# Turning six of eight chunks of a masked softmax through DRAM instead of four, with two raw tiles

## The edit

One chunk in four, not one in two, is turned by TensorE: chunks 0 and 4 of a tile. The other six of eight go through DRAM, in the lags 8 (VectorE's block transposes and the write), 9 (the read-back, one step behind the write of its own chunk), 13 (the high and the low part; 12 before) and 14 (`values`, as before). There are two raw tiles in place of one, each with a semaphore of its own, so that a read-back waits for the low part of the bounce two before. SyncE's stream is walked step by step like those of the other engines. In the last tile, which is turned by TensorE alone as before, the second pair of part buffers is laid over `q`, and `late` is ordered anew for one more pending bounced chunk.

```diff
+    TURN_EVERY = 4
+    PER_TILE = NC - NC // TURN_EVERY
     LAST = NT * NC
     LATE = LAST - NC
-    TURNS = LATE // 2
+    TURNS, BOUNCES = LATE // TURN_EVERY, LATE - LATE // TURN_EVERY
...
-    BY_PE, BY_DMA = 0, 1
-    PE_AV, DMA_FLIP, DMA_PARTS, DMA_AV = 10, 8, 12, 14
+    PE_AV, DMA_FLIP, DMA_BACK, DMA_PARTS, DMA_AV = 10, 8, 9, 13, 14
...
-        flip_raw = sb("flip_raw", [P, CH], F32)
+        flip_raw = sb("flip_raw", [P, 2, CH], F32)
...
-        z_back = sem("z_back")
+        z_back = [sem("z_back0"), sem("z_back1")]
...
-            return turned if i % 2 == 0 else flip[:, 1, :, :]
+            return turned if i % 2 == 0 else q[:, :, :, :].rearrange("p f h n -> p (f h n)")\
+                .rearrange("p (h n) -> p h n", h=2)
...
         def of_pe(s, back):
-            return (s - back) % 2 == BY_PE
-
-        def nth(k, s, back):
-
-            return PPB * k + (s - back) // 2
+            return (s - back) % TURN_EVERY == 0
+
+        def nth_turn(k, s, back):
+
+            return BODY // TURN_EVERY * k + (s - back) // TURN_EVERY
+
+        def nth_bounce(k, s, back):
+
+            a = s - back
+            return 2 * PER_TILE * k + a - (a + TURN_EVERY - 1) // TURN_EVERY
...
-            def bounce_out(k, j):
-
-                i = PPB * k + j
+            def bounce_out(k, s):
+
+                i = nth_bounce(k, s, DMA_FLIP)
+                at = nth_bounce(0, s, DMA_FLIP) % Z
                 sp.wait_ge(flipped, i + 1)
-                sp.dma_start(z_dram[j % Z, :, :], adj[:, 2 * j + 1, :]).then_inc(z_out[j % Z], 16)
-
-            def bounce_in(k, j, turnover):
-
-                i = PPB * k + j
-                if not is_static(k) or i >= 1:
-                    sp.wait_ge(flipped_lo, i)
-                sp.wait_ge(z_out[j % Z], 16 * (PPB // Z * k + j // Z + 1))
+                sp.dma_start(z_dram[at, :, :], adj[:, (s - DMA_FLIP) % BODY, :]).then_inc(z_out[at], 16)
+
+            def bounce_in(k, s):
+
+                i, at = nth_bounce(k, s, DMA_BACK), nth_bounce(0, s, DMA_BACK)
+                if not is_static(k) or i >= 2:
+                    sp.wait_ge(flipped_lo, i - 1)
+                sp.wait_ge(z_out[at % Z], 16 * (2 * PER_TILE // Z * k + at // Z) + 16)
                 for b in range(Q):
-                    if turnover and b == Q - 1:
-                        sp.wait_ge(out_sent[j // 4], 16 * k)
-                    sp.dma_start(flip_raw[b * B:(b + 1) * B, :].rearrange("k (a e) -> k a e", a=Q),
-                                 z_dram[j % Z, :, :].rearrange("(a k) (b e) -> b k a e", a=Q, b=Q)[b])\
-                        .then_inc(z_back, 16)
-
-            def eight(k, chunks=PPB):
-                for j in range(chunks):
-                    i = PPB * k + j
-                    later = not is_static(k) or k >= 1
-                    bounce_out(k, j)
-                    if not is_static(k) or 1 <= i < PAIRS - PPB + 1:
-                        sp.wait_ge(weighted, 2 * i)
-                        adj_load(i + PPB - 1, (j - 1) % PPB)
-                    bounce_in(k, j, later and j in (2, 6))
-                    if later and j in (2, 6):
-                        x1_load(2 * k + j // 4, j // 4)
-                    if later and j in (1, 5):
-                        store(2 * k - 2 + j // 4, j // 4)
...
+                    sp.dma_start(flip_raw[b * B:(b + 1) * B, at % 2, :].rearrange("k (a e) -> k a e", a=Q),
+                                 z_dram[at % Z, :, :].rearrange("(a k) (b e) -> b k a e", a=Q, b=Q)[b])\
+                        .then_inc(z_back[at % 2], 16)
+
+            def step(k, s):
+                u = s // NC
+                if not of_pe(s, DMA_FLIP) and live(k, s, DMA_FLIP):
+                    bounce_out(k, s)
+                if not of_pe(s, DMA_BACK) and live(k, s, DMA_BACK):
+                    bounce_in(k, s)
+                if s % 2 == 0 and live(k, s, DMA_BACK + 1):
+                    w = NC * k + (s - DMA_BACK - 1) // 2
+                    if not is_static(k) or w + NC < PAIRS:
+                        sp.wait_ge(weighted, 2 * w + 2)
+                        adj_load(w + NC, (s - DMA_BACK - 1) // 2 % NC)
+                if s % NC == 3 and of_tile(k, s, 3):
+                    store(2 * k + u - 3, 1 - u)
+                if s % NC == 5 and of_tile(k, s, 3):
+                    sp.wait_ge(out_sent[1 - u], 16 * (k - 1 + u))
+                    x1_load(2 * k + u - 1, 1 - u)
+
+            walk(sp, step)
+            bounce_in(NT // 2, 0)
...
                 if not of_pe(s, DMA_PARTS) and live(k, s, DMA_PARTS):
-                    i = nth(k, s, DMA_PARTS)
+                    i, at = nth_bounce(k, s, DMA_PARTS), nth_bounce(0, s, DMA_PARTS)
                     if not is_static(k) or i >= 2:
                         act.wait_ge(dma_av_done, i - 1)
-                    bounced_high(i, (s - DMA_PARTS) // 2 % 2)
+                    bounced_high(PER_TILE * k + at // 2, at % 2)
...
+            def bounced_high(turn, b):
+
+                act.wait_ge(z_back[b], 16 * Q * (turn + 1))
+                nc.scalar.activation(by_run(flip[:, b, HI, :]), raw_runs(b), ACT.Copy).then_inc(flipped_hi, 1)
...
-                    pe.wait_ge(flipped_lo, nth(k, s, DMA_AV) + 1)
-                    values(accP[a // NC], a % NC, flip[:, (s - DMA_AV) // 2 % 2, :, :]).then_inc(dma_av_done, 1)
+                    pe.wait_ge(flipped_lo, nth_bounce(k, s, DMA_AV) + 1)
+                    values(accP[a // NC], a % NC, flip[:, nth_bounce(0, s, DMA_AV) % 2, :, :]).then_inc(dma_av_done, 1)
...
             def late():
 
-                pe.wait_ge(turned_lo, TURNS)
-                values(accP[0], NC - 2, turned).then_inc(pe_av_done, 1)
-                bounced_values(LATE // 2 - 3, 1)
+                bounced_values(BOUNCES - 5, 2)
                 pe.wait_ge(masked, LAST)
                 late_turn(0)
+                bounced_values(BOUNCES - 4, 3)
                 late_turn(1)
                 late_values(0)
-                bounced_values(LATE // 2 - 2, 0)
+                bounced_values(BOUNCES - 3, 5)
                 late_turn(2)
                 late_values(1)
+                bounced_values(BOUNCES - 2, 6)
                 late_turn(3)
                 late_values(2)
-                bounced_values(LATE // 2 - 1, 0)
+                bounced_values(BOUNCES - 1, 7)
```

More of the change, by code:

```diff
@@ L722, in attention @@
     LATE = LAST - NC
-    TURNS = LATE // 2
+    TURNS, BOUNCES = LATE // TURN_EVERY, LATE - LATE // TURN_EVERY
     PAIRS = LAST // 2
-    PPB = BODY // 2
     Q = 4
@@ L810, in of_pe, with raw_runs @@
         def of_pe(s, back):
-            return (s - back) % 2 == BY_PE
-        def nth(k, s, back):
-            return PPB * k + (s - back) // 2
+            return (s - back) % TURN_EVERY == 0
[4 more added lines that the diff above has]
+            return 2 * PER_TILE * k + a - (a + TURN_EVERY - 1) // TURN_EVERY
         def by_run(part):
             return part.rearrange("p (g a r) -> p a g r", a=Q, g=Q)
-        def raw_runs():
-            return flip_raw[:, :].rearrange("p (a g r) -> p a g r", a=Q, g=Q)
+        def raw_runs(b):
+            return flip_raw[:, b, :].rearrange("p (a g r) -> p a g r", a=Q, g=Q)
         def of_tile(k, s, behind):
@@ L889, in _ @@
[L889 to L892, removed]
+                sp.dma_start(z_dram[at, :, :], adj[:, (s - DMA_FLIP) % BODY, :]).then_inc(z_out[at], 16)
[4 more added lines that the diff above has]
+                sp.wait_ge(z_out[at % Z], 16 * (2 * PER_TILE // Z * k + at // Z) + 16)
+                for b in range(Q):
+                    sp.dma_start(flip_raw[b * B:(b + 1) * B, at % 2, :].rearrange("k (a e) -> k a e", a=Q),
+                                 z_dram[at % Z, :, :].rearrange("(a k) (b e) -> b k a e", a=Q, b=Q)[b])\
+                        .then_inc(z_back[at % 2], 16)
@@ L926, in remainder @@
                 pool.wait_ge(flipped_hi, i + 1)
-                nc.gpsimd.tensor_tensor(by_run(flip[:, b, LO, :]), raw_runs(), by_run(flip[:, b, HI, :]).bitcast(F32),
+                nc.gpsimd.tensor_tensor(by_run(flip[:, b, LO, :]), raw_runs(b), by_run(flip[:, b, HI, :]).bitcast(F32),
                                         ALU.subtract).then_inc(flipped_lo, 1)
@@ L939, in step @@
                 if not of_pe(s, DMA_PARTS) and live(k, s, DMA_PARTS):
-                    remainder(nth(k, s, DMA_PARTS), (s - DMA_PARTS) // 2 % 2)
+                    remainder(nth_bounce(k, s, DMA_PARTS), nth_bounce(0, s, DMA_PARTS) % 2)
                 if live(k, s, -AHEAD):
@@ L948, in late @@
                 weight(*late_chunk(0)).then_inc(late_pool, 1)
+                remainder(BOUNCES - 4, 0)
                 deviation(NT - 3, 1)
                 weight(*late_chunk(2)).then_inc(late_pool, 1)
-                remainder(LATE // 2 - 2, 0)
+                remainder(BOUNCES - 3, 1)
                 weight(*late_chunk(4)).then_inc(late_pool, 1)
-                remainder(LATE // 2 - 1, 0)
+                remainder(BOUNCES - 2, 0)
```

(51 more changed lines are left out.)

## What the kernel has to compute

```python
def _L1_gnn_ref(x, S, W, U):          # x (4096, 256), S = adj (4096, 4096)
    S = S + jnp.eye(n, dtype=S.dtype)
    h = x @ W
    scores = h @ U @ h.T
    mask = S > 0
    scores = jnp.where(mask, scores, -jnp.inf)
    att = jax.nn.softmax(scores, axis=-1)
    att = att * mask.astype(att.dtype)
    S_tilde = S * att
    return S_tilde @ h

x = _layernorm(x + _L0_gnn_ref(x, adj, L0_gnn_W1, L0_gnn_W2), axis=-1)
x = _layernorm(x + _L1_gnn_ref(x, adj, L1_gnn_W, L1_gnn_U), axis=-1)
```

## Where the time went without the edit

| what | value |
|---|---|
| time, median of 3 | 1672.41 us (1672.4 to 1672.54) |
| profiled execution, its own time | 1673.26 us |
| its span | 1671.5 us |
| PE busy over the span | 98% |
| DVE, ACT, POOL busy over the span | 62%, 44%, 33% |
| GpSimd product with the adjacency (L922), one | 1347 ns, 252 of them |
| GpSimd low part of a bounced chunk (L927), one | 1306 ns, 124 of them |
| write of a bounced chunk to DRAM | 256.0 KB, lands 2.3 us after its issue, 124 of them |
| read-back of a bounced chunk | 4 issues of 64.0 KB, each lands after 2.0 us, 496 of them |
| adjacency load of two chunks | 512.0 KB, lands after 4.0 us, 128 of them |

### One profiled run, no edit

How to read it: one execution, slowest core, us unless ns; L and a number is a source line. 1 busy time by engine, 2 the same in 40 slices (tenths; PEclk the granted TensorE clock), 3 DMA queues, 4 the chain that set the end, 5 groups by cost and what they waited for, 6 DMA issues and landing times. The chain is left out here.

```text
span 1671.5 us, 28129 instructions
## 1 busy us (share of the span) xinstructions
PE 1640.1 (98%) x8288; PEld 1374.9 (82%) x8288; DVE 1028.5 (62%) x2482; ACT 731.6 (44%) x1438; POOL 543.4 (33%) x479
## 2 busy tenths in 40 slices
PE   8999999999999999999979999999999999999997
PEld 6888888888888888888868888888888888888876
DVE  5555454555566666566556776666766666766665
ACT  5554444455444444444324344344444344444343
POOL 0000000000000000000026666666676666666663
PEclk9999999999999999999999999999999999999999
DMA  7665555565556665566845555555555555555551
GB/s 284 221 199 191 181 198 178 188 200 190 203 187 217 217 211 191 201 222 218 295 146 169 165 184 184 172 178 186 177 175 183 176 175 182 185 174 178 182 171 54
DMA packets 173199, 317.06 MB, mean 190 GB/s; under 512 B 19040, under 2 KB 98912, under 8 KB 172256
## 3 DMA queue, kind: packets, MB, share of 16 engines
q1 hardware_dynamic: 166384, 300.75, 55.5%
q10 hardware_dynamic: 6768, 15.73, 2.5%
HBM read 263.98 MB, written 52.43 MB: 189 GB/s over the span
## 5 line engine op out<-in xcount | busy, mean ns | idle before, releaser
L421 DVE TENSOR_TENSOR adj_parts<-adj_raw,adj_parts 128x512 fp32r<-128x512 f32 x512 | 349.9, 692 | 315.3 <-ACT adj_parts L287 314.6
L287 ACT ACTIVATE adj_parts<-adj_raw 128x512 fp32r<-128x512 f32 x512 | 320.7, 631 | 392.9 <-PE aggP L552 390.0
L922 POOL TENSOR_TENSOR pm<-pm,adj 128x512 f32<-128x512 f32 x252 | 334.9, 1347 | 66.6 <-ACT pm L1007 60.5
L275 POOL TENSOR_TENSOR rstd<-veps,neg_half 128x1 f32<-128x1 f32 x32 | 18.0, 562 | 822.8 <-DVE veps L504 822.8
L1103 DVE CUSTOM_DVE_ANT_0 pm<-scoreP,bias 128x512 f32<-128x512 f32 x256 | 176.4, 689 | 169.0 <-PE scoreP L1213 166.2
L997 ACT ACTIVATE turned<-turn_att 128x512 fp32r<-128x512 f32 x124 | 74.3, 599 | 378.1 <-PE turn_att L1253 378.1
L927 POOL TENSOR_TENSOR flip_parts<-flip_raw,flip_parts 128x512 fp32r<-128x512 f32 x124 | 161.9, 1306 | 204.5 <-ACT flip_parts L1013 201.4
L1007 ACT ACTIVATE pm<-pm,nmax 128x512 f32<-128x512 f32 x256 | 182.1, 715 | 85.8 <-DVE nmax L1112 85.8
L550 PE MATMUL aggP<-adj_parts,node_x 128*128 128x512 f32 x512 | 201.6, 394 | 7.8 <-DVE adj_parts L421 7.8
L1211 PE MATMUL scoreP<-node_h,q 128*128 128x512 f32 x512 | 202.6, 396 | 1.2 <-DVE q L1055 1.2
L550 PE MATMUL aggP<-adj_parts,node_h 128*128 128x512 f32 x512 | 202.2, 395 | 0.0
(11 more groups left out here) (163 smaller groups left out, 2650.5 us busy)
## 6 DMA issues: line engine op xcount, KB each, us to landing
adj_raw<-adjT SPq DMA_DIRECT2D x256, 512.0 KB, 3.4
adj<-adjN SPq DMA_DIRECT2D x128, 512.0 KB, 4.0
zd<-adj SPq DMA_DIRECT2D x124, 256.0 KB, 2.3
flip_raw<-zd SPq DMA_DIRECT2D x496, 64.0 KB, 2.0
x1T<-src_parts ACTq DMA_DIRECT2D x7, 1024.0 KB, 8.8
node_h<-x1T SPq DMA_DIRECT2D x14, 512.0 KB, 6.3
src_raw<-xT SPq DMA_DIRECT2D x8, 512.0 KB, 4.9
h1T<-outT ACTq DMA_DIRECT2D x8, 512.0 KB, 3.6
```

The costliest lines, as they stand in the source:

```text
L287: return nc.scalar.activation(out, value, ACT.Copy)
L421: return nc.vector.tensor_tensor(out, value, high.bitcast(F32), ALU.subtract)
L922: return nc.gpsimd.tensor_tensor(pm[:, slot(a), :], pm[:, slot(a), :], adj[:, a, :], ALU.mult)
```

## On the chip

Change in run time: +5.6%.

The changed kernel takes 1766.56 us in the median (1762.91 to 1768.14), against 1672.41 us: 1.056 times as long, with an interval of 1.0552 to 1.0577. It is slower by 94 us, where 23 us faster was forecast. The profiled execution spans 1761.0 us.

A forecast was written before the change was run, and what follows sets the result against it. TensorE was taken to bound the attention: 1672.4 us, less 28.5 for 62 removed turns, plus 5 given back by slack and tail, makes about 1649 us, range 1642 to 1668, with chance 0.82 for faster.

The forecast's parts named there:

- TensorE bounds the attention, and what leaves its stream shortens the kernel: Attention, 850 to 1250 us: TensorE busy 395.61 of 400 us, so removing turns shortens the kernel unless another engine becomes the limit.
- A turn costs 0.46 us, so 62 of them 28.5 us: TensorE's stream: a step takes 0.91 us with a turn, 0.45 without; taking out 62 of 124 turns saves 28.5 us.
- GpSimd at 76% and the DMA engines at 0.75 are not the limit: Attention: 62 more low parts put GpSimd at about 293 of 387 us, below TensorE's share; DMA share estimated at 0.75.
- About 5 us are given back by slack, at the raw tile: Raw-tile refill and tile starts: 0.1 to 0.2 us lost per tile on average, plus a little tail, together 5 us.
- The strongest way to the other side: SyncE: read-backs held behind earlier low parts delay loads; 1.2 us per tile, 38 us, about 1682 us; chance of slower 0.13.

## Afterwards

### Why the prediction was wrong

**The main cause.** The change made SyncE, which issues every transfer of the attention in order, the limit. Each round of it is an adjacency load of 512 KB, 0.4 to 0.5 us later a write of a bounced chunk, a stop until that write has landed, and a read-back. The write lands after 4.4 us, where it had landed after 2.2 us ahead of the load, and the two chunks that a round serves took 6.82 us (rounds of 6.67 and 7.22 us stand in the chain of waits), against 6.17 us in the kernel before, where TensorE set the pace. A chunk went from 3.09 to 3.41 us, which over 256 chunks is 82 of the 94 us. Three runs show it. With the read-back one step later (and the adjacency load with it, and six buffers in DRAM) the time was 1660.48 us, and SyncE's waits for writes fell from 253 to 7 us in 750. With the adjacency load alone moved behind the write it was 1684.52 us. With the changed kernel's order, lags and two raw tiles but only the four bounces of the kernel before it was 1729.12 us, so 58 us are lost without any bounce more, and the two further bounces add 37 us to that, net of the turns that they save.

The Trainium skill, on the page "DMA: Bandwidth & Descriptors", section "Queues, rings and completion order", says that SyncE has one row of rings over the 16 DMA engines, that each engine consumes a ring's descriptors in order, and that the increment of a transfer's semaphore lands only after every earlier write of that engine. By that a write counts as landed only after the load that was issued ahead of it. In the run with the load moved behind the write the landings agree (2.2 us ahead of a load, 4.2 us behind one in the same trace); what went on inside a ring no trace here shows.

**TensorE bounds the attention, and what leaves its stream shortens the kernel.** Right for the kernel before, where TensorE was busy 395.61 of 400 us (850 to 1250 us). The condition that nobody else becomes the limit failed: in the changed kernel it was busy 360.13.

**A turn costs 0.46 us, so 62 of them 28.5 us.** Nearly right. In the kernel with the later read-back, where TensorE runs nearly without stops, the last score matmuls of successive steps start at

```profile
1209.30 0.39 PE L1230 MATMUL scoreP<-node_h,q 128*128 128x512 f32 x1
...
1212.54 0.39 PE L1230 MATMUL scoreP<-node_h,q 128*128 128x512 f32 x1
...
1215.37 0.39 PE L1230 MATMUL scoreP<-node_h,q 128*128 128x512 f32 x1
```

so a step with a turn takes 3.24 us and one without 2.83, a difference of 0.41 us, or 25 us for the 62 turns taken out. That kernel gained 12 us of these. Its 750 us hold 248 chunks, 3.02 us each; TensorE stands still 12.9 us in them, against 4.5 us in the kernel before, which is 8.4 of the 13 us that are missing.

**GpSimd at 76% and the DMA engines at 0.75 are not the limit.** Right, and seen in the kernel with the later read-back: GpSimd busy 573 of 750 us, 76%, DMA share 0.74, and faster than before. In the changed order, with each read-back cut to a quarter of its bytes, the DMA share fell from 0.67 to 0.54 and one execution took 1740.86 us: only 26 of the 94 us came back.

**About 5 us are given back by slack, at the raw tile.** This is the step that failed: against the 28.5 us of turns that were to be gained, about 123 us were given back and not 5. The prediction took the 4.75 us from low part to low part from the kernel before, and asked only whether the two raw tiles turn over in time. After the change SyncE waited 1.0 us in 750 for low parts: the raw tile was no limit at all. What was left out is the other wait of the read-back, for its own write. The diff shows where it comes from: the adjacency load moved from behind the write to ahead of it, and the read-back follows one step behind the write, with only one other write between them at most. The wait itself was not new. In the kernel before, the read-back followed its write with only the adjacency load between them, and SyncE stopped about 120 us in 750 for writes; but the writes landed after 2.2 us, and 232 us of waits for low parts were left as slack. The sum carried no term for SyncE's stream, neither its issues (1.74 us for the four of a read-back) nor its stops.

**The strongest way to the other side was a read-back held behind the low part of two bounces before, at 1682 us.** This rival, 38 us of stalls in place of the 5, named the right engine for the wrong reason: SyncE was late and delayed adjacency loads and low parts, but held by writes and not by low parts, and the loss was nearly ten times the 10 us that it gave.

What stays open: how much of the 106 us that the later read-back gave back belongs to the lag itself and how much to the load that moved with it, and why TensorE stands still 8.4 us more in that kernel than before. Where the rest of the 13 us between its 25 us of removed turns and its gain of 12 went is open too. No run put four bounces into the old order of load and write with the new lags.

### What to carry to other kernels

An engine that only issues transfers has a timeline too. Before its order is changed, add up one round of it, issues and landings that it stops for, and hold the sum against the pace of the bounding engine: here 6.67 and 7.22 us against 6.17. How much it can bear shows in its waits for compute, here 232 us in 750 before the change and 1 us for low parts after it. A landing read from the old trace holds only for the old neighbours: a small transfer that somebody stops for should go out ahead of a large one, or the stop should come a step later.

### What had not been expected of the hardware

The mask's VectorE instruction (L1083, one 128x512 fp32 tile in, bf16 out) takes 421 ns at its shortest, within 2 ns in all these traces, but its mean differs much: 538 ns before, 691 ns in the changed kernel, 823 ns in the kernel with the later read-back. It does not follow GpSimd's load alone: with the changed order and only four bounces it was 679 ns, at a GpSimd share of 0.61 against 0.65 before. A long one beside a GpSimd instruction, in the timeline of the changed kernel: it takes 1.14 us and ends 0.28 us after GpSimd's low part:

```profile
1235.50 1.27 POOL L933 TENSOR_TENSOR flip_parts<-flip_raw,flip_parts 128x512 fp32r<-128x512 f32 x1 [0.99 <-ACT flip_parts L1021]
1235.91 1.14 DVE L1083 TENSOR_SCALAR bias<-adj 128x512 bf16<-128x512 f32 x1
```

The Trainium skill, on the page "SBUF — State Buffer", section "SBUF: two separate sides", says that GpSimd and a VectorE instruction that runs in a two-port mode or has two inputs in SBUF share a pair of ports under an exclusive lock, and that the loser waits for the whole instruction of the other. These two rows agree with it; that this one-input instruction runs in a two-port mode, and that the lock makes the difference between the means, no run here shows. VectorE was busy 607 of 750 us in the kernel with the later read-back, against 507 before, and did not set the time while TensorE was busy 737; but its slack had shrunk.
